# A one-hot matrix with the slot as innermost index, compared with one row of numbers instead of a table

## The edit

Before, `onehot` is indexed (partition, slot, column): for a column, its 128 slots lie 64 elements apart, and the comparison reads a table `place_of` of 128x64 slot numbers per partition, which ScalarE fills once. After, `onehot` is (partition, column, slot), the slots of a column lie side by side, and the comparison reads the row `iota_b` of 128 numbers again for every column, and each column's slot number again for all 128 slots. The table, its fill and the wait for it are gone. The number of elements compared and the matmuls are the same.

```diff
-        place_of = sb("place_of", [P, P, NT], BF16)
-        onehot = sb("onehot", [P, P, NT], BF16)
+        onehot = sb("onehot", [P, NT, P], BF16)
...
-            ac.wait_ge(S.scores_saved, NM)
-            ac.activation(place_of[:, :, :], iota_i[:, :].unsqueeze(2).broadcast_to([P, P, NT]), ACT.Copy
-                          ).then_inc(S.place_of_ready, 1)
...
                 ve.wait_ge(S.rank_psum, q + 1)
-                ve.wait_ge(S.place_of_ready, 1)
...
                 ve.wait_ge(S.slot16_ready, q + 1)
-                ve.tensor_tensor(onehot[:, :, a], place_of[:, :, a], slot_hi16[:, a].unsqueeze(1).broadcast_to([P, P, JS]),
+                ve.tensor_tensor(onehot[:, a, :], iota_b[:, :].unsqueeze(1).broadcast_to([P, JS, P]),
+                                 slot_hi16[:, a].unsqueeze(2).broadcast_to([P, JS, P]),
                                  ALU.is_equal).then_inc(S.onehot_ready, 1)
...
                 for j in range(i * JS, (i + 1) * JS):
-                    x = mm(banks[7][:, 64:64 + 2 * CT_], onehot[:, :, j], tokhot[:, j, :],
+                    x = mm(banks[7][:, 64:64 + 2 * CT_], onehot[:, j, :], tokhot[:, j, :],
                            start=(j == 0), stop=(j == NT - 1))
```

More of the change, by code:

```diff
@@ L222, in tower @@
             cand_ready above_ready cnt_ready cnt_psum flag_ready inc_ready thr_ready thr_first
-            masked_ready gteq_ready rank_psum place_steps place_of_ready taken_ready onehot_ready list_psum listf_ready list_ready
+            masked_ready gteq_ready rank_psum place_steps taken_ready onehot_ready list_psum listf_ready list_ready
             nb_ready resb_ready nbT_psum nbT_ready w1hi_ready w1lo_ready nhi_ready nlo_ready mm1_psum gelu_done hhi_ready hlo_ready w2hi_ready w2lo_ready down_done mm2_psum final_done slot_ready slot16_ready lohot_ready tokhot_ready b2hi_ready b2neg_ready sel_init""".split()
```

## What the kernel has to compute

```python
def balanced_assignment(scores):          # scores: (8192, 8), C = 1024
    taken = jnp.zeros((T,), dtype=bool)
    for e in range(E):
        s = jnp.where(taken, -jnp.inf, scores[:, e])
        _, idx = jax.lax.top_k(s, C)
        parts.append(idx)
        taken = taken.at[idx].set(True)
    return jnp.concatenate(parts)
...
routed = feat[sort_by_expert].reshape(E, C, D)
h = layer_norm(routed, ln_g, ln_b)
h = gelu(einsum('ecd,edf->ecf', h, w1) + b1[:, None, :])
h = einsum('ecf,efd->ecd', h, w2) + b2[:, None, :]
out = routed + h
```

## Baseline

| what | value |
|---|---|
| time, median of 3 | 892.68 us (892.49 to 893.18) |
| profiled execution | 892.58 us, span 890.8 us |
| PE busy | 809.8 us (91%) |
| VectorE (DVE) busy | 742.3 us (83%) |
| ScalarE (ACT) busy | 612.2 us (69%) |
| GpSimd (POOL) busy | 340.6 us (38%) |
| chain that ended last | PE 52%, DVE 4%, the list matmuls (L1500) alone 5% |

### Its profile

One profiled execution on the slowest core, in us unless ns is written; L12 is line 12 of the kernel. 1 busy time (PEld: TensorE's weight loads), 2 busy tenths in 40 slices (PEclk: granted clock), 3 DMA queues, 4 the chain that ended last, 5 costly groups with the idle time before them and its releaser, 6 DMA issues.

```text
span 890.8 us, 15124 instructions
## 1 busy us (share of the span) xinstructions
PE 809.8 (91%) x4848; PEld 699.5 (79%) x4848; DVE 742.3 (83%) x1710; ACT 612.2 (69%) x1241; POOL 340.6 (38%) x460
## 2 busy tenths in 40 slices
PE   6999999999999998403599999999999999999996
PEld 5878888888888886302389889888998899988996
DVE  4589999999999999888698988989889889896441
ACT  2589889899889987330674757758567486674872
POOL 5235665555566654600203314233042330333421
PEclk9999999999999999755698989999899899998999
DMA  7311222222222211100404104133041230411110
GB/s 194 114 34 33 60 60 63 65 56 57 56 57 56 60 37 49 43 30 7 142 2 144 47 13 149 36 100 98 3 154 43 72 125 1 155 42 31 55 41 25
DMA packets 33807, 58.11 MB, mean 65 GB/s; under 512 B 5614, under 2 KB 25538, under 8 KB 33730
## 3 DMA queue, kind: packets, MB, share of 16 engines
q0 software_dynamic: 9216, 28.06, 11.4%
q1 hardware_dynamic: 23554, 28.47, 9.8%
q10 hardware_dynamic: 960, 0.63, 0.2%
HBM read 40.23 MB, written 16.91 MB: 64 GB/s over the span
## 4 chain that ended last, share of the span: by engine, by line
PE 52%; DVE 4%; issue 1%; DMA 1%; ACT 1%; POOL 0%; POOLq 0%; DVEq 0%; ACTq 0%
PE bank L1523 22%; PE bank L1540 21%; PE bank L1500 5%; PE bank L1375 2%; PE bank L1538 1%; DVE above L1081 1%; DVE cnt L1085 1%; DMA hrow<-h_rows,lists 1%; PE bank L1431 1%; PE bank L1485 0%; DVE cand L1077 0%; POOL out_rows L488 0%; PE bank L1416 0%; DVE steps L933 0%; DVE flag L1102 0%
## 5 line engine op out<-in xcount | busy, mean ns | idle before, releaser
L481 POOL DMA_INDIRECT hrow<-h_rows,lists x64 | 68.2, 1065 | 254.2 <-DVE lists L1178 210.2
L719 ACT ACTIVATE hf<-bank,b1s 128x512 f32<-128x512 f32 x128 | 87.6, 684 | 90.1 <-PE bank L1523 52.3
L1540 PE MATMUL bank<-w2hi,hhi 128*128 128x256 f32 x512 | 148.6, 290 | 0.0
L1540 PE MATMUL bank<-w2lo,hhi 128*128 128x256 f32 x512 | 144.5, 282 | 0.0
L1540 PE MATMUL bank<-w2hi,hlo 128*128 128x256 f32 x512 | 144.5, 282 | 0.0
L1209 DVE TENSOR_TENSOR hlo<-hf,hhi 128x512 fp32r<-128x512 f32 x128 | 87.4, 687 | 29.0 <-ACT hhi L726 28.3
L488 POOL DMA_INDIRECT out_rows<-xhat,lists x64 | 65.1, 1017 | 119.4 <-DVE xhat L1217 102.7
L1369 PE MATMUL bank<-proj,eT 128*128 128x265 f32 (+1 forms) x384 | 99.2, 395 | 1.4 <-DVE r L955 1.4
L1540 PEld LDWEIGHTS bank<-w2hi,hhi 128*128 128x128 f32 x512 | 97.6, 191 | 1.7
L1540 PEld LDWEIGHTS bank<-w2lo,hhi 128*128 128x128 f32 x512 | 97.7, 191 | 1.2
L1540 PEld LDWEIGHTS bank<-w2hi,hlo 128*128 128x128 f32 x512 | 97.4, 190 | 0.0
(11 more groups left out here) (204 smaller groups left out, 2010.6 us busy)
## 6 DMA issues: line engine op xcount, KB each, us to landing
h_rows<-hrow SPq DMA_DIRECT2D x16, 520.0 KB, 3.2
w1s<-in_w SPq DMA_DIRECT2D x8, 1024.0 KB, 5.7
w2s<-in_w SPq DMA_DIRECT2D x8, 1024.0 KB, 9.4
erow<-in_table,row_of POOLq DMA_INDIRECT x64, 3.6
b2s<-in_b SPq DMA_DIRECT2D x8, 128.0 KB, 3.5
hrow<-h_rows,lists POOLq DMA_INDIRECT x64, 2.8
out_rows<-xhat,lists POOLq DMA_INDIRECT x64, 2.5
work<-in_proj ACTq DMA_DIRECT2D x1, 340.0 KB, 4.2
```

The lines of the kernel that those rows point to most:

```text
L481: pl.indirect_dma_start(grow[:, kb, s, :], None, h1_rows, which).then_inc(g_rows[kb][s], 16)
L719: ac.activation(hf[:, f % 2, :], banks[f % 2][:, :], ACT.Gelu_apprx_tanh, bias=b1s[:, e % 2, f:f + 1]).then_inc(S.gelu_done, 1)
L1540: x = mm(banks[2 + s][:, 0:D], h[:, f, a], w[:, f, :], start=False, stop=(f == FC - 1 and n == 2))
```

## Measured

New time over old: 1.0259, so slower.

The kernel after takes 916.15 us (915.01 to 917.19), before 892.93 us in the same session: 1.0259 times as long, interval 1.0242 to 1.0277. The profiled execution has a span of 915.0 us, against 890.8 before. TensorE is now busy 86% of the span, VectorE 85%.

What follows compares the result with a forecast made beforehand. The prediction took TensorE to bound the kernel where the change acts, with VectorE close behind. Steady lists (15.4 us) and the first list (3.6 us) made 19 us, plus 1 us for the clock: 912 us, range 902 to 921.

Steps and rivals of the forecast that it cites:

- The direction and the main cause: VectorE's list comparisons: one element per step instead of two, about 2.28 us each instead of 1218 ns; slower, chance 0.88.
- That TensorE waits for each comparison: Steady experts' lists: TensorE waits for each comparison, so the list ends 2.2 us later, seven times: 15.4 us.
- a piece of 16 matmuls: List matmuls on TensorE: contiguous weights make 16 matmuls take about 1 us in place of 1.4.
- the first list: First list, wholly on the path: counting and w1lo come before its writing, at 422.9 instead of 419.3: 3.6 us later.
- The clock: TensorE's gaps may keep its clock low a little longer: 1 us added.
- The sum: Whole kernel: 15.4 us for seven steady lists and 3.6 us for the first, together 19 us, plus 1 us for the clock.
- The other side: Comparison stays at two elements per step: steady lists cost 3.9 us instead of 5.7, kernel ends near 879.5 us; faster, chance 0.09.

## Review

### Why the prediction was right, and which steps of it were off

**The direction and the main cause: right.** The prediction was 912 us, within 902 to 921, from a comparison that falls from two elements per step to one because one of its inputs now repeats a single number along the innermost index. It estimated 2.28 us, from another comparison on VectorE with such an input (625 ns for 448 elements); the trace has 2283 ns in place of 1218, and the kernel took 916.15 us against 892.93. With each slot number stored twice, so that all operands step by one over a pair, and the rest of the change kept, the comparison took 1218 ns again and the kernel 879.19 us. So the main cause of the measured slowdown is the comparison at half its pace: 37 us between two kernels that differ only in how the slot numbers are laid out for it. The Trainium skill, Vector Engine (DVE) Microarchitecture Reference, section 5.1, says that one element read 16 times as an input of a two-source operation on 2-byte data ran at one result per cycle; these traces agree: 2283 ns for 2048 elements with one element read 128 times, and 2284 ns with one read 16 times, in the old layout.

**That TensorE waits for each comparison: right, its size too large.** The prediction had the list end 2.2 us later in each of seven steady experts. It ended 1.6 us later in six of them and 1.3 in the last: 9.54 us after the comparisons start, where it had been 7.94. The term that was mis-sized is a piece of 16 matmuls. It was put at 1.0 us, from two matmuls with contiguous weights that took 60 to 70 ns each. Those stream 128 columns; with the 16 columns of the list a piece takes 0.6 us. The sum over the seven is 11 us instead of 15.4.

**The wait for the gathered rows: missed.** The sum ended with the list's matmuls for the steady experts. In VectorE's program order several calls stand between the comparisons and the writing of the list, among them w1lo, the low part of the next weights (1.2 us). With the comparisons 4.3 us longer, the list comes 2.3 us after its matmuls instead of 0.25 us, the first gather starts 10.7 us behind the first list matmul instead of 7.4, and TensorE waits ahead of the next expert's transposes: 15.5 us of such waits after, 6.9 before, 8.6 us more. With the writing of the list moved ahead of those steps alone, these waits fell to 9.3 us and the kernel from 916.15 to 909.80 us (by 5.3 us with each set against the kernel before, measured beside it). That shows that a part of them is the lateness of the list; the rest was not separated. The same order of calls had been counted for the first list, and there it held: 3.6 us forecast, 3.55 us measured. It should have been asked of every list.

**The clock: no loss seen behind the lists.** 1 us had been added for a clock that stays low after TensorE's gaps. Right behind a steady list the granted clock is 0.50, the lower of its two levels, for some 4 us, before and after alike (us, PE busy, granted clock, DMA share, GB/s):

```profile
644.00:646.00 2.00, 2.00 (x6) 0.50 0.06 12
646.00:648.00 2.00, 2.00 (x6) 0.50 0.32 87
```

```profile
658.00:660.00 2.00, 2.00 (x5) 0.50 0.01 4
660.00:662.00 2.00, 2.00 (x6) 0.50 0.01 4
```

Over the 10 us behind each of the seven steady lists the granted clock averages 0.79 before and 0.81 after.

**The sum.** 11 (lists of the steady experts) + 3.6 (first list) + 8.6 (waits for rows) = 23.2 us, of which some 0.3 us are counted twice at the first expert, whose transposes start 4.1 us later in all. The medians differ by 23.2 us and the spans of the two profiled executions by 24.2, so about 1 us of the latter stays open. The forecast, 15.4 + 3.6 + 1 = 20 us, came near in part by luck: one term was 4 us too large and one of 9 us was absent.

**The other side: its price came out, in part by luck.** The prediction named 879.5 us, should the comparison keep its pace, from lists that end 1.8 us earlier. That kernel exists, by pairs of slot numbers, at 879.19 us, but its terms are others. The list ends 2.7 us earlier (5.24 us after the comparisons start, not 7.94). TensorE then waits for rows as well, up to 1.6 us ahead of the transposes of a steady expert, 16.7 us in all with the first expert against 6.9 before. And the granted clock behind the seven lists averages 0.93 instead of 0.79: 10 us at the lower level instead of 29. As six `up` matmuls took 2.76 us at the lower level and 1.39 at the higher, those 19 us are worth, by estimate, up to 9.5 us. The clock's share of the gain was not tried by itself.

**The layout alone.** With the fast comparison the contiguous weights are worth 13 us (891.91 to 879.19 us), what the clock gave back included. With the slow one they are worth nothing that can be measured (914.77 us with the old layout, 916.15 us with the new): TensorE only reaches the next wait sooner.

### To carry to other kernels

An operand that repeats one number along the innermost index took this 2-byte comparison from two elements per step to one (1218 to 2283 ns), in either layout; where a number must be repeated, store it twice and let the innermost index run over the pair (1218 ns again). Before a matmul's weights are laid out better, ask who will end the wait there: the gain is only paid out where TensorE, and not the engine that makes the weights, is the last. And when one engine gets longer in front of a hand-over, follow its program order past the hand-over: what is queued behind it (here the writing of a list, and with it a gather) comes late as well.

### What was not expected of the hardware

A 128x128 block of 2-byte weights whose elements lie 64 apart costs 89 ns per matmul, and one of adjacent elements 27 ns, with 16 columns streaming. The first is (5.83 - 0.23) / 63 from the 64 matmuls of a steady list, the second (0.58 - 0.17) / 15 from a piece of the first list; 0.23 and 0.17 us are the duration of a single matmul. Both hardly change with the clock: at the first list, with a granted clock of 0.50, 64 strided matmuls took 5.74 us and 16 contiguous ones 0.58 us, and in steady experts, where the clock stood at its higher level when the list began, 5.83 and 0.55 us. A weight load alone shows 216 ns against 104. The Trainium skill, TensorE: Matmul & The Clock Gate, section "Weight-path perf modes", says that a load of 128 non-fp32 columns reads 32 bits at a time, two bf16 numbers, and counts strided weights in. Here the strided ones took 3.3 times as long; whether that width is the reason was not tried.

The strided list matmuls also go with a lower clock. Before the change TensorE runs the 64 of them without a gap, yet the granted clock fell from 1.00 to 0.50 within the list, at about 641.2 us of a list from 637.7 to 643.6 us, and stayed there until about 648 us. With contiguous weights and the fast comparison, where the list takes 3.1 us, it did not fall at all behind four of the seven steady lists.
